# A decoder kernel with a windowed attention stage: TensorE's steps put into a loop, and the order of work within a step changed on ScalarE and VectorE

## The chip, the cores and the metric

The kernel runs on one core of a Trainium2 chip. Its time is the device time of one execution in microseconds. TensorE is called PE below, its weight loads PEld, VectorE DVE, ScalarE ACT, GpSimd POOL and SyncE, which issues the DMAs, SP.

## The reference

The input is 32 sequences of 128 tokens with 128 channels. Two small attention stages come first, self attention (A) and cross attention (B), with 16 heads of 8 channels. Then come six layers of windowed attention and a gated MLP, of which the windowed attention matters here:

```python
def attn_layer(x, Wqkv, qs, ksc, Wo):          # 16 heads of 64, window 32
    q, k, v = split(x @ Wqkv)
    q = l2norm(q) * qs;  k = l2norm(k) * ksc
    q = q * cos * scale + rotate_half(q) * sin * scale
    k = k * cos / scale + rotate_half(k) * sin / scale
    out = local_attention(q, k, v)             # softmax over the own and the previous window
    return out @ Wo
...
x = attn_layer(shift_tokens(x)) + x;  x = ffn_layer(shift_tokens(x)) + x   # six times; each token takes half its channels from the one before
```

## The kernel before

Everything is written by hand: each engine has its own instruction stream, and semaphores order them. A layer's windowed attention is cut into 128 groups (`GROUPS`): 32 sequences by 4 groups of 4 heads. A group goes through a software pipeline, one stage per step, and each engine does in step `j` the stages of several groups at once; the class `WIN` holds how many steps each stage lags behind the projection. Eight steps (`STEPS`) are two sequences. The first five steps of a layer (`FILL`) run while the previous layer's MLP ends, the other 123 are the windowed stage, and eight more drain the pipeline while the MLP begins.

What each engine does in a step, in its program's order:

- PE: projection of q and k into one PSUM bank (L737, three matmuls 128x512; it waits until ACT has squared the group before, `c_sq`), turn of the probabilities (L797), projection of v (L737), four turns of the rotated heads (L730), output projection (L848, two halves; it waits for ACT's copy of the sums, `c_sum`), scores of the group five steps back with their mask (L769, L776), and sums of values (L828) of the group seven steps back, ahead of which stand the waits of `sums_ready`: for the values that DMAs have moved to other partitions (`c_moved`), for DVE's scaling (`c_scaled`) and for ACT's copy (`c_vout`). In every fourth step PE also turns the input of the next sequence (L714, L715).
- DVE: product with the cosines (L1550) and the sines (L1558) from the projection's bank, reciprocal of the sums of exponentials (L1590) and scaling (L1600) of the group six steps back, maximum of the scores (L1582), norms (L1565) and their clamp (L1575) from ACT's squares. In every fourth step, the split step, it also waits for ACT's `xt_high` and makes `xt_low` (L1532), then adds the projected output to `y` (L1607), which PE awaits ahead of the next output projection.
- ACT: copy of values and turned probabilities (L1120), squares (L1100), copy of the turned heads (L1091), four exponentials with their sums (L1109), copy of the value sums (L1129), and in the split step `xt_high` (L1080).
- POOL: sum of the cosine and sine parts (L1269), for each two groups a pow for the norms (L1277), and the two products with it (L1289).

The scores of one step are reduced and exponentiated in the same step; their reciprocal and scaling come in the next. ACT, DVE and POOL run the 123 steps by `windowed`: eleven steps written out, a hardware loop of 13 bodies of eight steps, eight steps written out. In a loop the thresholds of the waits come out of registers. PE runs them by `windowed_straight`, 123 steps written out. The two attention stages run in loops on all engines, PE too.

Of the kernel before, what the change touches and what calls it, by code (L numbers as in the profile page):

```python
# [78 lines left out]
FILL = 5  # L79
# [71 lines left out]
def build(nc, x_in, ctx_in, a_w, a_m, b_wq, b_bq, b_wk, b_bk, b_wv, b_bv, b_wo, b_bo, wqkv, q_scale, k_scale,  # L151
          wo, ln_g, ln_b, w1, b1, w2, b2, const_d, out):
    with ExitStack() as stack:
# [273 lines left out]
        def windowed(eng, step, layer):  # L427

            bodies = GROUPS // STEPS
            for n in range(FILL, 2 * STEPS):  # L430
                step(layer, n // STEPS, n % STEPS)
            with eng.Fori(2, bodies - 1) as it:
                for j in range(STEPS):
                    step(layer, it, j)
            for j in range(STEPS):
                step(layer, bodies - 1, j)

        def windowed_straight(step, layer):

            for n in range(FILL, GROUPS):  # L440
                step(layer, n // STEPS, n % STEPS)

        def middle(eng, mlp_step, layer):

            with eng.Fori(2, NQ // 2) as it:
# [136 lines left out]
        def _(pe):  # L582
# [225 lines left out]
            def sums_ready(layer, it, j):  # L808

                if here(it, j, WIN.value):  # L810
                    jl = (j - WIN.value) % STEPS
                    if jl % 2 == 0:

                        pe.wait_ge(c_moved[jl // 2], 64 * (layer * ENDED + it + (1 if j >= WIN.value else 0)))
                    if here(it, j, WIN.scale):

                        pe.wait_ge(c_scaled, layer * GROUPS + it * STEPS + j - WIN.scale + 1)
                    pe.wait_ge(c_vout, layer * VOUTS + it * STEPS + j + 1)

            def win_sum_values(layer, it, j):  # L820
                if here(it, j, WIN.value):
                    sums_ready(layer, it, j)
                    for n, (lower, width) in enumerate(((0, DH), (DH, PAD), (DH + PAD, PAD))):
                        for e in range(2):
                            for i in range(2):
                                rows = slice(i * KEYS, (i + 1) * KEYS)
                                out_ps = last_sum_ps[i] if last_sum(it, j) else sum_ps[(j - WIN.scale) % 2][:, i, :]
                                last = nc.tensor.matmul(out_ps[e * DH:(e + 1) * DH, lower:lower + width], values_of(j, i, e, n),  # L828
                                                        vout[j][rows, e * P + lower:e * P + lower + width],
                                                        start=True, stop=True, tile_position=(i * KEYS, e * DH))  # L830
                    last.then_inc(c_value, 1)

            def win_project_out(layer, it, j):
                if isinstance(it, int) and it == 0 and j == STEPS - 1:
                    pe.wait_ge(s_wo_in, 16 * (layer + 1))
                if here(it, j, WIN.out):
                    m = layer * GROUPS + it * STEPS + j - WIN.out
                    jl = (j - WIN.out) % STEPS
                    b = it * 2 + (j - WIN.out) // NG
                    if jl % NG == 0:  # L840

                        if has(b - 1):
                            pe.wait_ge(c_yadd, layer * NB + b)
                        pe.wait_ge(c_xsplit, layer * NB + xt_before(b))
                    pe.wait_ge(c_sum, m + 1)
                    for i in range(2):
                        k = 2 * (jl % NG) + i
                        last = nc.tensor.matmul(acc_ps[:, 0:P], prob_t[(j - 1) % 2][:, i, :], wo_sb[:, k * P:(k + 1) * P],  # L848
                                                start=(k == 0), stop=(k == 2 * NG - 1))
                    if jl % NG == NG - 1:  # L850
                        last.then_inc(c_wo, 1)
# [115 lines left out]
                second_inputs(0)  # L967

            def body(layer, last):
                windowed_straight(win_step, layer)  # L970
                drain(layer)
                middle(pe, mlp_step, layer)
                if not last:
                    pe.wait_ge(c_vout, (layer + 1) * VOUTS)
                    pe.wait_ge(c_sum, (layer + 1) * GROUPS)
                    begin(layer + 1)
                mlp_turn(layer, 4, 0)
                mlp_up(layer, 4, 0)
                if not last:
                    pe.wait_ge(s_f_xt, (layer + 1) * NQ)  # L980
                    win_products(layer + 1, 0, 0)
                mlp_down(layer, 4, 0)
                if not last:
                    win_products(layer + 1, 0, 1)
                mlp_up(layer, 4, 1)
                if not last:
                    win_products(layer + 1, 0, 2)
                mlp_down(layer, 4, 1)
                if not last:
                    win_products(layer + 1, 0, 3)  # L990
                mlp_down(layer, 5, 0)
                if not last:
                    win_products(layer + 1, 0, 4)
                    second_inputs(layer + 1)
# [5 lines left out]
        def _(act):  # L1000
# [85 lines left out]
            def win_copy_heads(layer, it, j):  # L1086
                if here(it, j, WIN.turn):
                    g = layer * GROUPS + it * STEPS + j - WIN.turn
                    jl = (j - WIN.turn) % STEPS
                    act.wait_ge(c_heads, g + 1)  # L1090
                    nc.scalar.activation(qk_t[jl % 4][:, :], heads_ps[:, :], ACT.Copy).then_inc(c_qk, 1)  # L1091

            def win_square(layer, it, j):
                if here(it, j, 0):
                    g = layer * GROUPS + it * STEPS + j

                    act.wait_ge(c_sin, g + 1)
                    if has(it * STEPS + j - 1):
                        act.wait_ge(c_nrm2, g)
                    nc.scalar.activation(squares[:, :, :].rearrange("t h d -> t (h d)"), proj_ps[:, :], ACT.Square).then_inc(c_sq, 1)  # L1100
# [11 lines left out]
            def win_copy_values(layer, it, j):  # L1112
                fresh, turned = here(it, j, 0), here(it, j, WIN.probs)
                if fresh or turned:
                    if turned:
                        act.wait_ge(c_pturn, layer * GROUPS + it * STEPS + j - WIN.probs + 1)
                    if fresh:
                        act.wait_ge(c_vproj, layer * GROUPS + it * STEPS + j + 1)
                    cols = slice(0 if turned else 2 * P, 4 * P if fresh else 2 * P)
                    nc.scalar.activation(vout[j][:, cols], value_ps[:, cols], ACT.Copy).then_inc(c_vout, 1)  # L1120
# [10 lines left out]

            def win_copies(layer, it, j):
                win_copy_values(layer, it, j)
                win_square(layer, it, j)
                win_copy_heads(layer, it, j)
                win_exponentials(layer, it, j)
                win_copy_sums(layer, it, j)

# [253 lines left out]
        def _(dve):  # L1392
# [149 lines left out]
            def win_cos(layer, it, j):  # L1542
                if here(it, j, 0):
                    g = layer * GROUPS + it * STEPS + j
                    if has(it * STEPS + j - 2):

                        dve.wait_ge(c_rot, g - 1)
                    dve.wait_ge(c_proj, g + 1)
                    got = proj_ps[:, :].rearrange("t (a h d) -> t a h d", a=2, h=HG)
                    nc.vector.tensor_tensor(by_cos[j % 2][:, :, :, :], got, table(rot_cos, layer).unsqueeze(2).to_broadcast([P, 2, HG, DH]), ALU.mult).then_inc(c_cos, 1)  # L1550
# [34 lines left out]
            def win_recip(layer, it, j):  # L1585
                if here(it, j, WIN.scale):
                    m = layer * GROUPS + it * STEPS + j - WIN.scale
                    jl = (j - WIN.scale) % STEPS
                    dve.wait_ge(c_exp, m + 1)
                    nc.vector.reciprocal(rsum[jl % 2][:, :], psum_raw[jl % 2][:, :]).then_inc(c_rsum, 1)  # L1590
# [16 lines left out]
                    nc.vector.tensor_tensor(seq(y, b), seq(y, b), acc_ps[:, 0:P], ALU.add).then_inc(c_yadd, 1)  # L1607

            def win_step(layer, it, j):
                win_cos(layer, it, j)  # L1610
                win_sin(layer, it, j)
                win_recip(layer, it, j)
                win_scale(layer, it, j)
                win_max(layer, it, j)
                win_norms(layer, it, j)
                win_clamp(layer, it, j)
                win_tok_next(layer, it, j)
                win_split_next(layer, it, j)
                win_add(layer, it, j)
# [224 lines left out]
```

## Time and profile before

| | |
|---|---|
| median of 3 runs | 4238.05 us (4232.95 to 4238.43) |
| the profiled execution's own time | 4238.05 us |
| its span, first to last instruction | 4236.2 us |
| mean granted clock of TensorE | 0.983 |
| busy share of the span: PE, DVE, ACT, POOL | 91%, 78%, 76%, 80% |

The span is what the rows add up to; the 1.85 us around it come on top. The shares are means over stages with different limits. A busy PE is not PE at its peak, since matmuls overlap and their ends are modelled.

### The profile page before, as it was taken

How to read it: one execution, taken by the hardware profiler on the slowest of the kernel's cores; microseconds unless marked ns; L12 is line 12 of the kernel's file. 1: busy time of each engine (PE TensorE's matmuls, PEld its weight loads, DVE VectorE, ACT ScalarE, POOL GpSimd, SP SyncE). 2: the span in 40 equal slices, each digit the busy share in tenths (PEclk: the TensorE clock that was granted, in tenths of full speed). 3: DMA queues.
4: the chain of work that ended last, by engine and by line, in shares of the span. 5: the costliest groups of instructions: out<-in, count | busy, mean ns of one | idle time of the engine just before them, and what ended most of it. 6: DMA issues, size and time to landing. Idle time of an engine off the chain costs nothing.

```text
span 4236.2 us, 163553 instructions
## 1 busy us (share of the span) xinstructions
PE 3855.6 (91%) x61792; PEld 3145.5 (74%) x61792; DVE 3322.2 (78%) x8896; ACT 3215.2 (76%) x11601; POOL 3373.9 (80%) x2461
## 2 busy tenths in 40 slices
PE   7998886999989999889999899999899998999997
PEld 5665664877867777777777777777677777777786
DVE  7998887777777777777777687777777776877775
ACT  6988994888857888758888668887488886688884
POOL 4554447999968999869999689999599997899992
PEclk9999997999999999999999999999999999999999
DMA  3000001111112111111111121111111111111111
GB/s 83 0 0 1 0 0 31 35 37 35 36 37 52 36 36 35 38 52 35 36 35 35 35 55 35 36 36 37 51 37 35 37 35 36 39 35 35 37 35 43
DMA packets 302004, 145.50 MB, mean 34 GB/s; under 512 B 83989, under 2 KB 293779, under 8 KB 301459
## 3 DMA queue, kind: packets, MB, share of 16 engines
q1 hardware_dynamic: 301458, 137.25, 13.4%
q8 instruction: 461, 7.55, 0.8%
q14 instruction: 85, 0.69, 0.1%
HBM read 21.85 MB, written 2.10 MB: 6 GB/s over the span
## 4 chain that ended last, share of the span: by engine, by line
PE 56%; DVE 20%; ACT 11%; issue 10%; POOL 2%; DVEq 1%; SPq 0%; ACTq 0%; DMA 0%; POOLq 0%
PE bank L737 17%; PE bank L848 8%; PE pair L828 6%; PE pair L776 6%; PE bank L730 6%; ACT pair L1109 5%; PE pair L769 5%; PE pair L904 4%; DVE by_sin L1558 3%; PE bank L797 3%; DVE top L1506 3%; DVE top L1582 2%; DVE prob L1600 2%; DVE qk_parts L1481 2%; PE bank L920 1%
## 5 line engine op out<-in xcount | busy, mean ns | idle before, releaser
L1277 POOL TENSOR_TENSOR rnorm<-norm2g,neg_half 128x16 f32<-128x16 f32 x384 | 1115.5, 2905 | 147.1 <-DVE norm2g L1575 146.8
L1109 ACT ACTIVATE pair<-pair,top 128x64 f32<-128x64 f32 x3072 | 885.7, 290 | 265.0 <-DVE top L1582 265.0
L1269 POOL TENSOR_TENSOR rotated<-by_cos,by_sin 128x512 f32<-128x512 f32 x768 | 985.2, 1283 | 70.8 <-DVE by_sin L1558 68.8
L1289 POOL TENSOR_TENSOR rotated<-rotated,rnorm 128x512 f32<-128x512 f32 x768 | 784.9, 1043 | 0.5
L1100 ACT ACTIVATE squares<-bank 128x512 f32<-128x512 f32 x768 | 458.7, 597 | 355.9 <-DVE by_sin L1558 318.9
L737 PE MATMUL bank<-wqkv_high,xt_high 128*128 128x512 f32 (+1 forms) x1536 | 661.7, 431 | 12.7 <-ACT squares L1100 11.6
L1109 ACT ACTIVATION_READ_ACCUMULATOR pair<-pair,top 128x1 f32 x3072 | 638.7, 208 | 0.0
L776 PE MATMUL pair<-qk_t 64*32 64x64 f32 (+1 forms) x18432 | 608.9, 217 | 0.0
L1550 DVE TENSOR_TENSOR by_cos<-bank,rot_cos 128x512 f32<-128x512 f32 x768 | 528.2, 688 | 91.4 <-PE bank L737 64.4
L848 PE MATMUL bank<-wo_sb,prob_t 128*128 128x128 f32 x3072 | 531.4, 296 | 70.6 <-DVE y L1607 40.3
L828 PE MATMUL pair<-vout_all 64*64 64x64 f32 x6096 | 433.9, 227 | 118.3 <-DVE prob L1600 76.5
L1582 DVE TENSOR_REDUCE top<-pair 128x4 f32<-128x256 f32 x768 | 323.8, 422 | 265.8 <-PE pair L776 265.8
L848 PEld LDWEIGHTS bank<-wo_sb,prob_t 128*128 128x128 f32 x3072 | 405.0, 192 | 170.3 <-DVE y L1607 88.0
L1120 ACT ACTIVATE vout_all<-bank 128x512 f32<-128x512 f32 (+1 forms) x810 | 474.7, 586 | 73.0 <-PE bank L737 58.1
L1565 DVE TENSOR_REDUCE norm<-squares 128x8 f32<-128x512 f32 x768 | 519.0, 676 | 10.6 <-ACT squares L1100 10.0
L1558 DVE TENSOR_TENSOR by_sin<-bank,sin_now 128x512 f32<-128x512 f32 x768 | 521.9, 680 | 0.0
L737 PE MATMUL bank<-wqkv_low,xt_high 128*128 128x512 f32 (+1 forms) x1536 | 521.8, 340 | 0.0
L737 PE MATMUL bank<-wqkv_high,xt_low 128*128 128x512 f32 (+1 forms) x1536 | 521.6, 340 | 0.0
L1259 POOL TENSOR_TENSOR kz_parts<-qk_parts,cst 128x512 fp32r<-128x512 f32 x256 | 266.1, 1040 | 307.8 <-DVE qk_parts L1481 307.8
L730 PE MATMUL bank<-cst,rotated 128*128 128x128 f32 x3072 | 464.0, 274 | 0.0
L776 PEld LDWEIGHTS pair<-qk_t 64*32 64x32 f32 (+1 forms) x18432 | 458.3, 116 | 0.0
L1091 ACT ACTIVATE qk_t<-bank 128x512 f32<-128x512 f32 x768 | 455.2, 593 | 1.6 <-PE bank L730 1.6
(151 smaller groups left out, 9004.1 us busy)
## 6 DMA issues: line engine op xcount, KB each, us to landing
vmoved<-vout_all SPq DMA_DIRECT2D x1152, 64.0 KB, 2.1
ctx_all<-vout_all SPq DMA_DIRECT2D x384, 64.0 KB, 2.1
wqkv_sb<-in_L_ffn_Wqkv_dram SPq DMA_DIRECT2D x36, 256.0 KB, 3.9
ctx_all<-y SPq DMA_DIRECT2D x48, 128.0 KB
ctx_all<-y SPq DMA_DIRECT2D x48, 127.0 KB
wo_sb<-in_L_ffn_Wo_dram SPq DMA_DIRECT2D x6, 512.0 KB, 10.2
out_dram<-y SPq DMA_DIRECT2D x8, 256.0 KB, 3.5
w_sb<-in_L_ffn_W_dram SPq DMA_DIRECT2D x6, 341.0 KB, 3.3
```

The source lines that it names most:

```text
L730: last = nc.tensor.transpose(heads_ps[:, k * P:(k + 1) * P], flat[:, k * P:(k + 1) * P], ident)
L737: last = nc.tensor.matmul(dst, a[slot][:, :], w[:, which, cols], start=(n == 0), stop=(n == 2))
L776: last = nc.tensor.matmul(win_ps[jl % 2][lower:lower + n, e, i * KEYS:(i + 1) * KEYS], qk_t[jl % 4][rows, q0:q0 + n], qk_t[jl % 4][rows, k ...
L828: last = nc.tensor.matmul(out_ps[e * DH:(e + 1) * DH, lower:lower + width], values_of(j, i, e, n), vout[j][rows, e * P + lower:e * P + low ...
L848: last = nc.tensor.matmul(acc_ps[:, 0:P], prob_t[(j - 1) % 2][:, i, :], wo_sb[:, k * P:(k + 1) * P], start=(k == 0), stop=(k == 2 * NG - 1))
L1109: last = nc.scalar.activation(at, at, ACT.Exp, bias=top[jl % 2][:, h:h + 1], accum_out=psum_raw[jl % 2][:, h:h + 1])
L1269: nc.gpsimd.tensor_tensor(rotated[j % 4][:, :, :, :], by_cos[j % 2][:, :, :, :], by_sin[j % 2][:, :, :, :], ALU.add).then_inc(c_rot, 1)
L1277: nc.gpsimd.tensor_tensor(rnorm[slot][:, :, :].rearrange("t g n -> t (g n)"), norm2g[slot][:, :, :].rearrange("t g n -> t (g n)"), neg_hal ...
L1289: nc.gpsimd.tensor_tensor(at, at, rnorm[slot][:, i, :].unsqueeze(2).to_broadcast([P, 2 * HG, DH]), ALU.mult).then_inc(c_unit, 1)
L1550: nc.vector.tensor_tensor(by_cos[j % 2][:, :, :, :], got, table(rot_cos, layer).unsqueeze(2).to_broadcast([P, 2, HG, DH]), ALU.mult).then_ ...
L1558: nc.vector.tensor_tensor(rows(by_sin[j % 2]), got, rows(sin_now), ALU.mult).then_inc(c_sin, 1)
L1565: nc.vector.tensor_reduce(pair[:, :, 0:1], squares[:, :, :], AX_X, ALU.add).then_inc(c_nrm2, 1)
```

## The change

PE runs the windowed stage by `windowed`, as the others do: 19 steps of each layer written out, 13 bodies of eight steps in a loop. In the loop the waits of `sums_ready` are made between the two halves of the output projection; in the steps that are written out they stay ahead of the sums. On ACT the copy of the turned heads goes ahead of the square. On DVE reciprocal and scaling go ahead of the products with cosines and sines. No operation on data is added or removed.

```diff
--- before.py
+++ after.py
@@ -435,11 +435,6 @@
             for j in range(STEPS):
                 step(layer, bodies - 1, j)
 
-        def windowed_straight(step, layer):
-
-            for n in range(FILL, GROUPS):
-                step(layer, n // STEPS, n % STEPS)
-
         def middle(eng, mlp_step, layer):
 
             with eng.Fori(2, NQ // 2) as it:
@@ -819,7 +814,8 @@
 
             def win_sum_values(layer, it, j):
                 if here(it, j, WIN.value):
-                    sums_ready(layer, it, j)
+                    if isinstance(it, int):
+                        sums_ready(layer, it, j)
                     for n, (lower, width) in enumerate(((0, DH), (DH, PAD), (DH + PAD, PAD))):
                         for e in range(2):
                             for i in range(2):
@@ -845,6 +841,8 @@
                     pe.wait_ge(c_sum, m + 1)
                     for i in range(2):
                         k = 2 * (jl % NG) + i
+                        if i and not isinstance(it, int):
+                            sums_ready(layer, it, j)
                         last = nc.tensor.matmul(acc_ps[:, 0:P], prob_t[(j - 1) % 2][:, i, :], wo_sb[:, k * P:(k + 1) * P],
                                                 start=(k == 0), stop=(k == 2 * NG - 1))
                     if jl % NG == NG - 1:
@@ -967,7 +965,7 @@
                 second_inputs(0)
 
             def body(layer, last):
-                windowed_straight(win_step, layer)
+                windowed(pe, win_step, layer)
                 drain(layer)
                 middle(pe, mlp_step, layer)
                 if not last:
@@ -1131,8 +1129,8 @@
 
             def win_copies(layer, it, j):
                 win_copy_values(layer, it, j)
+                win_copy_heads(layer, it, j)
                 win_square(layer, it, j)
-                win_copy_heads(layer, it, j)
                 win_exponentials(layer, it, j)
                 win_copy_sums(layer, it, j)
 
@@ -1607,10 +1605,10 @@
                     nc.vector.tensor_tensor(seq(y, b), seq(y, b), acc_ps[:, 0:P], ALU.add).then_inc(c_yadd, 1)
 
             def win_step(layer, it, j):
+                win_recip(layer, it, j)
+                win_scale(layer, it, j)
                 win_cos(layer, it, j)
                 win_sin(layer, it, j)
-                win_recip(layer, it, j)
-                win_scale(layer, it, j)
                 win_max(layer, it, j)
                 win_norms(layer, it, j)
                 win_clamp(layer, it, j)
```

## Rows read from the trace of the kernel before

**Rows 1.** GpSimd's timeline, one loop body of eight steps (start us, us, engine, line, operation; in brackets the idle time before it and what ended it).

```profile
936.00 2.91 POOL L1277 TENSOR_TENSOR rnorm<-norm2g,neg_half 128x16 f32<-128x16 f32 x1 [0.84 <-DVE norm2g L1575]
...
952.00 2.91 POOL L1277 TENSOR_TENSOR rnorm<-norm2g,neg_half 128x16 f32<-128x16 f32 x1 [0.85 <-DVE norm2g L1575]
...
967.58 2.91 POOL L1277 TENSOR_TENSOR rnorm<-norm2g,neg_half 128x16 f32<-128x16 f32 x1 [0.83 <-DVE norm2g L1575]
```

**Rows 2.** The timeline of all engines over a usual step.

```profile
950.94 0.50 PE L737 MATMUL bank<-wqkv_high,xt_high 128*128 128x512 f32 x1
...
951.16 0.29 ACT L1109 ACTIVATE pair<-pair,top 128x64 f32<-128x64 f32 x1 [0.32 <-DVE top L1582]
...
951.75 0.17 DVE L1575 TENSOR_REDUCE norm2g<-norm 128x8 f32<-128x16 f32 x1
...
952.34 0.40 ACT L1129 ACTIVATE prob_t<-pair 128x256 f32<-128x256 f32 x1
...
952.79 0.71 PE L848 MATMUL bank<-wo_sb,prob_t 128*128 128x128 f32 x4
952.79 0.68 DVE L1558 TENSOR_TENSOR by_sin<-bank,sin_now 128x512 f32<-128x512 f32 x1
953.39 0.17 DVE L1590 RECIPROCAL rsum<-psum_raw 128x4 f32<-128x4 f32 x1
953.43 0.24 PE L769 MATMUL pair<-band_b,ident_b 64*32 64x128 bf16 x4
...
953.51 0.60 ACT L1100 ACTIVATE squares<-bank 128x512 f32<-128x512 f32 x1 [0.29 <-DVE by_sin L1558]
953.60 0.42 DVE L1600 TENSOR_TENSOR prob<-pair,rsum 128x256 f32<-128x256 f32 x1
...
954.35 0.42 DVE L1582 TENSOR_REDUCE top<-pair 128x4 f32<-128x256 f32 x1 [0.33 <-PE pair L776]
...
954.55 0.49 PE L737 MATMUL bank<-wqkv_high,xt_high 128*128 128x512 f32 x1
...
954.81 0.29 ACT L1109 ACTIVATE pair<-pair,top 128x64 f32<-128x64 f32 x1 [0.21 <-DVE top L1582]
```

**Rows 3.** Waits over the whole run (us in total, times, longest us).

```profile
DVE xt_low L1532 <- ACT xt_high L1080: 179.9, 180, 1.7
...
PE pair L828 <- DVE prob L1600: 76.5, 168, 0.8
```

**Rows 4.** The timeline around a split step.

```profile
957.07 0.24 PE L769 MATMUL pair<-band_b,ident_b 64*32 64x128 bf16 x4
...
958.56 0.50 PE L737 MATMUL bank<-wqkv_high,xt_high 128*128 128x512 f32 x1
...
960.65 0.68 DVE L1550 TENSOR_TENSOR by_cos<-bank,rot_cos 128x512 f32<-128x512 f32 x1
```

**Rows 5.** The timeline of a drain step, where DVE waits for the exponentials.

```profile
1194.79 0.39 ACT L1129 ACTIVATE prob_t<-pair 128x256 f32<-128x256 f32 x1
1194.94 0.18 DVE L1590 RECIPROCAL rsum<-psum_raw 128x4 f32<-128x4 f32 x1 [0.37 <-ACT pair L1109]
```

**Rows 6.** PE's weight loads, first attention stage: straight code, then inside the loop.

```profile
57.73 0.15 PEld L591 LDWEIGHTS pair<-cst,tok 128*128 128x128 f32 x1
57.97 0.52 PEld L612 LDWEIGHTS bank<-xt,wpad 128*128 128x128 f32 x4
...
85.94 0.14 PEld L591 LDWEIGHTS pair<-cst,tok 128*128 128x128 f32 x1
86.17 0.52 PEld L612 LDWEIGHTS bank<-xt,wpad 128*128 128x128 f32 x4
```

**Rows 7.** The view of line 612, idle before it (us, times).

```profile
  issue: 5.4, 25
```

**Rows 8.** Busy time of each engine (and instructions) in layer 2's windowed stage, 123 steps.

```profile
core 0: us, PE busy (x) PEld busy (x) DVE busy (x) ACT busy (x) POOL busy (x), PEclk, DMA share, GB/s
1301.00:1785.00 484.00, 461.41 (x8709) 383.83 (x8700) 381.81 (x949) 392.84 (x1505) 455.46 (x308) 1.00 0.16 39
```

**Rows 9.** DMA queues of the page.

```profile
q8 instruction: 461, 7.55, 0.8%
```

## The prediction

> **What bounds the kernel now.** I read the list of waits first, then the timeline of VectorE (DVE), ScalarE (ACT), TensorE (PE) and GpSimd (POOL) in the windowed stage. That stage is 123 steps in each of six layers. POOL's pow repeats every four steps, 15.58 us apart in one half of a loop body and 16.00 in the other, which holds DVE's jump back [rows 1]: 31.58 us for eight steps, 3.95 a step, so 6 x 123 x 3.95 = 2913 us of the span. The reader is to see four chains that nearly touch. PE in a usual step has 3.61 us of work from one projection to the next and no gap in it [rows 2]. Once in four steps DVE must wait about 1 us for ACT's `xt_high`, and PE is then held at its sums until DVE's scaling is through [rows 3]. Nothing has much room, so the order on DVE decides.
>
> **Lengths**, start to start, with step starts P counted at PE's projection [rows 2]: P to output projection 1.85; that to the score matmuls 0.64; these to DVE's max 0.92; scores to next P 1.12, and 1.49 in every fourth step, where PE turns an input ahead of it [rows 4]; max to exponentials 0.46; exponentials to ACT's copy of the sums 1.18; sin to the next on DVE 0.60; sin to square 0.72; square to P 0.65 (its 0.60 and 0.05 for the hop, which is 0.04 from max's end to the exponentials); reciprocal to scaling 0.21; scaling to the next on DVE 0.34 (0.42 less the 0.08 by which sin's successor overlaps it); scaling's end to PE 0.06, taken like the other hops. DVE takes up the reciprocal 0.15 after ACT's copy starts, where it has to wait for the exponentials [rows 5]; so exponentials to reciprocal is 1.33. After the split step DVE is free 2.09 after P [rows 4].
>
> **DVE's order (reciprocal and scaling ahead of cos and sin).** Nothing is added. But the reciprocal of a step needs the exponentials of the step before. In a usual step DVE's last work ends at 951.92 and the exponentials allow a reciprocal at 952.34 + 0.15 = 952.49, 0.57 later [rows 2, 5]. So far DVE fills that time with cos and sin; now cos, sin, the square behind them on ACT, and PE's next projection, which waits for that square, are queued behind the exponentials. A chain over two steps appears: exponentials to projection 1.33 + 0.21 + 0.34 + 0.60 + 0.72 + 0.65 = 3.85, projection to exponentials 1.85 + 0.64 + 0.92 + 0.46 = 3.87, together 7.72, or 3.86 a step against PE's 3.61.
>
> **ACT's order (heads ahead of square).** PE's four turns of the heads stand ahead of the output projection (P + 1.85), and the square waits for sin until P + 3.1 to 4.0 (laid out below). The heads copy has the square's shape, 0.60 us, and goes into that idle time: nothing. If the cover were gone it would be 0.60 in each of 738 steps, 443 us. In step 0 ACT has the square behind it at 3.96 + 0.52 = 4.48, and the exponentials can start at 4.50, so these are not pushed.
>
> **PE's wait ahead of the second half of the output projection.** In the loop the waits for scaling, values and moved values stand 1 us earlier. Behind them in PE's queue are half the projection, the scores (for which DVE's max waits), the sums and the next P. With the new DVE order the scaling is mostly there: see below. The moved values were made seven steps before, so their wait is past.
>
> **Four steps laid out** (us from P of the step after a split; each time is the latest of its causes). Step 0: DVE free 2.09, scaling 2.30, PE goes on 2.78, scores 3.12, cos 2.64, sin 3.24, square 3.96, max 4.04, exponentials 4.50; P1 = 3.96 + 0.65 = 4.61. Step 1: reciprocal 5.83, scaling 6.04, cos 6.38, sin 6.98, square 7.70, P2 = 8.35; scores 7.10, max 8.02, exponentials 8.48. Step 2: reciprocal 9.81, scaling 10.02, PE goes on at 10.50, sin 10.96, square 11.68, P3 = 12.33; scores 10.84, max 11.76, exponentials 12.22. Step 3: reciprocal 13.55, sin 14.70, square 15.42; scores 14.82, P4 = 14.82 + 1.49 = 16.31, which PE sets. Against 15.58 that is 0.73 more in four steps. The other half has DVE's jump in both kernels: I leave its 0.42. So 1.46 for each body, and 13 bodies x 6 layers = 78: **114 us**. In the 19 straight steps of each layer PE's wait stays late, the orders are new: 0.15 a step (a little under 0.73 / 4), x 114 = **17 us**.
>
> **PE as a loop.** The attention stage has PE in a loop. A weight load behind a turn starts 0.24 after it in straight code and 0.23 inside the loop's body, so waits on registers cost under 0.01 there; after a jump back PE's loads sat idle 0.216 (5.4 us over 25) [rows 6, 7]. In the new loop PE waits in the step after the jump anyway (2.78 against 1.85 + 0.30), so 0.6 us of a late start is covered: 0. Uncovered it would be 78 x 0.22 = 17 us. There are about eleven register waits in a step; at the 0.01 that the rows can hide, all in series, 104 x 6 x 0.11 = 69 us. I take 0 for the likeliest, as the rows behind queued matmuls show, and keep 69 as the upper end.
>
> The instructions themselves are the open cost. PE runs (8709 + 8700) / 123 = 142 in a step [rows 8], so the new body has over 1130, while an attention body has, by the code's counts, a quarter to a third of that. The whole program fetched 461 blocks in 7.55 MB [rows 9], whose time is 0.8% of 16 engines x 4236 us, 1.2 us each. Whether the body's start is still at hand after a jump no row shows. From below 0; from above two or three blocks in a row, 2.4 to 3.5 us a body less the 0.6 covered: 1.8 to 2.9, x 78 = 140 to 226 us. The rows nearest are the attention loops, which jump in 0.22, so I take 0. The Trainium skill, "Advanced Engine Details and Errata", ISA Cache, gives TensorE 128 KB, lines of 256 instructions, and "Only 2 cache lines!". By the first the whole body stays in, by the second it doesn't while an attention body nearly does; the sum would be 4370 or some 4510 to 4600.
>
> **Sum**: 4236.2 + 114 + 17 = 4367 for the span; the profiled execution took 4238.05, 1.85 around the span, and is itself the median. 4369, rounded to **4370 us**, 3.1% slower.
>
> **Rivals.**
> *PE's loop stalls at its jump or its waits.* The mechanism above. For it: a body far larger than any looped so far. Against it: the attention loops. 4370 + 69 = 4439 with the waits alone, 4510 to 4596 with fetches.
> *Faster: the scaling early lets PE through.* PE idles 76.5 us ahead of its sums for the scaling, 168 times [rows 3]; with the scaling first and nothing else later it would be 4238 - 76 = 4162. It decides at the point where the exponentials are through before DVE is free; they are 0.57 late in the usual step. Only the step after a split fulfils it, and there the square comes 0.7 later instead.
> *No change: the delays fall into idle time.* PE loses 15.58 - 4 x 3.61 = 1.1 us in four steps now, which a chain of 3.86 might use. But 3 x 3.86 + 4.61 = 16.2 is already over 15.58; each step would have to be 0.18 us shorter than I have it. 4238. Half of that is a smaller loss, 4250 to 4300.
>
> **Chances.** As laid out (4300 to 4440) 0.55; PE's loop 0.20 (0.07 waits, 0.13 fetches); a smaller loss 0.10; none 0.06; faster 0.09. Within 0.2% (8.5 us) is about what a measurement tells from no change. Slower 0.85, same 0.06, faster 0.09. The range: 4440 to 4560 takes in the waits and the lower part of the fetches, some 0.14, and 4262 to 4300 some 0.09: 4262 to 4560 holds 0.8. For the likeliest alone 4300 to 4440.
>
> **What would show it.** The POOL pow repeats every 32.6 to 33 us per body instead of 31.58. DVE's reciprocal sits idle 0.4 us or so for the exponentials in three steps of four. PE waits ahead of L737 for ACT's square (0.37, 0.13 and 0.29 in steps 1 to 3) and hardly ahead of its sums. The blocks in the instruction queue fall by more than half if the body stays at hand; if they don't, and PE idles 2 us or more at its first projection in each body, the loop rival holds. I am wrong if the exponentials come before DVE is free: then DVE's reciprocal shows no wait.

## The result, and the profile after

The changed kernel took 4420.87 us (median of 4 runs, 4417.56 to 4424.2) against 4235.81 (4232.95 to 4238.43) for the one before on the same chip: a ratio of 1.0437, with a 95% interval of 1.0419 to 1.0455, or 185 us more. The sign and the range of the forecast held; its size did not: 132 us were forecast. The profiled execution took 4427.8 us with a span of 4426.0.

The head of the page after, and its row of the instruction queue, to read against the table of before and [rows 9]:

```profile
span 4426.0 us, 165249 instructions
PE 3970.7 (90%) x61792; PEld 3172.2 (72%) x61792; DVE 3390.3 (77%) x8896; ACT 3246.4 (73%) x11601; POOL 3398.2 (77%) x2461
...
q8 instruction: 133, 2.18, 0.2%
```

Each engine has the same work and all have lost a little share: no engine became the bound, the steps became longer. GpSimd's timeline, as in [rows 1]:

```profile
1010.76 2.90 POOL L1275 TENSOR_TENSOR rnorm<-norm2g,neg_half 128x16 f32<-128x16 f32 x1 [0.31 <-DVE norm2g L1573]
...
1027.40 2.90 POOL L1275 TENSOR_TENSOR rnorm<-norm2g,neg_half 128x16 f32<-128x16 f32 x1 [0.32 <-DVE norm2g L1573]
...
1044.47 2.90 POOL L1275 TENSOR_TENSOR rnorm<-norm2g,neg_half 128x16 f32<-128x16 f32 x1 [0.32 <-DVE norm2g L1573]
```

16.64 and 17.07 us for four steps, 33.71 for a body of eight, where before it was 31.58. That is 2.13 more, x 78 = 166 us; the other 19 us of the 185 lie in the steps that are written out.

The waits of the changed kernel (what waited, for what; us in all, times, longest), as in [rows 3]:

```profile
ACT squares L1098 <- DVE by_sin L1556: 591.6, 754, 1.8
...
DVE rsum L1588 <- ACT pair L1107: 193.1, 563, 0.5
DVE xt_low L1530 <- ACT xt_high L1078: 176.5, 180, 1.6
...
PEld bank L732 <- ACT squares L1098: 139.9, 452, 1.8
PEld bank L846 <- issue: 122.4, 240, 1.0
...
PEld bank L846 <- ACT vout_all L1118: 106.3, 467, 0.3
```

DVE's reciprocal now waits for the exponentials, 563 times, 0.34 us each: the forecast's chain over two steps. PE waits ahead of its projection for the square. But the last two rows stand at the output projection, and the last is for a thing that the forecast did not lay out: ACT's copy of the values and of the turned probabilities, which are in one bank, 467 times. It is seen in a usual step, here the timeline of all engines from one projection to the next, as in [rows 2]:

```profile
1018.51 0.50 PE L732 MATMUL bank<-wqkv_high,xt_high 128*128 128x512 f32 x1
...
1019.99 0.18 DVE L1588 RECIPROCAL rsum<-psum_raw 128x4 f32<-128x4 f32 x1 [0.32 <-ACT pair L1107]
1020.10 0.62 ACT L1118 ACTIVATE vout_all<-bank 128x512 f32<-128x512 f32 x1
...
1020.28 0.30 PEld L846 LDWEIGHTS bank<-wo_sb,prob_t 128*128 128x128 f32 x2
...
1020.77 0.30 PEld L846 LDWEIGHTS bank<-wo_sb,prob_t 128*128 128x128 f32 x2 [0.19 <-ACT vout_all L1118]
...
1021.19 0.10 PEld L764 LDWEIGHTS pair<-band_b,ident_b 64*32 64x32 bf16 x4
...
1022.11 0.42 DVE L1580 TENSOR_REDUCE top<-pair 128x4 f32<-128x256 f32 x1 [0.28 <-PE pair L771]
1022.51 0.50 PE L732 MATMUL bank<-wqkv_high,xt_high 128*128 128x512 f32 x1
```

What ACT copies at 1020.10 PE made in this same step: the turn of the probabilities and the v projection. The copy ends at 1020.72; the second half of the output projection starts at 1020.77, and the scores, on which max, exponentials and the next reciprocal hang, at 1021.19. That is 2.68 after the projection at 1018.51.

### The profile page after: what moved, and what is told of

Same layout as the page of the kernel before. It is cut to its first block, busy times and chain, and to the rows that moved or that the text cites. A ratio compares the mean times of both kernels' runs of the same rounds, so it can differ in the third digit from the quotient of the medians.

```text
span 4426.0 us, 165249 instructions
## 1 busy us (share of the span) xinstructions
PE 3970.7 (90%) x61792; PEld 3172.2 (72%) x61792; DVE 3390.3 (77%) x8896; ACT 3246.4 (73%) x11601; POOL 3398.2 (77%) x2461
## 3 DMA queue, kind: packets, MB, share of 16 engines
q8 instruction: 133, 2.18, 0.2%
## 4 chain that ended last, share of the span: by engine, by line
PE 37%; DVE 29%; ACT 21%; issue 10%; DVEq 1%; POOL 1%; SPq 0%; ACTq 0%; DMA 0%; POOLq 0%
PE bank L732 11%; ACT pair L1107 11%; PE bank L846 6%; DVE by_cos L1548 6%; DVE by_sin L1556 5%; ACT squares L1098 5%; PE pair L902 4%; PE pair L771 4%; DVE top L1580 4%; PE bank L725 4%; PE pair L764 3%; DVE top L1504 3%; PE bank L792 2%; DVE qk_parts L1479 2%; PE bank L918 2%
## 5 line engine op out<-in xcount | busy, mean ns | idle before, releaser
L846 PE MATMUL bank<-wo_sb,prob_t 128*128 128x128 f32 x3072 | 667.7, 307 | 138.8 <-DVE y L1605 51.9
L846 PEld LDWEIGHTS bank<-wo_sb,prob_t 128*128 128x128 f32 x3072 | 453.7, 191 | 311.7 <-issue 122.4
L1107 ACT ACTIVATION_READ_ACCUMULATOR pair<-pair,top 128x1 f32 x3072 | 625.1, 203 | 0.0
L824 PE MATMUL pair<-vout_all 64*64 64x64 f32 x6096 | 454.0, 226 | 40.0 <-issue 40.0
```

The source lines that it names most:

```text
L1107: last = nc.scalar.activation(at, at, ACT.Exp, bias=top[jl % 2][:, h:h + 1], accum_out=psum_raw[jl % 2][:, h:h + 1])
```

## The experiments

Each is compared with the kernel before on the same chip. The edits are to the kernel before where nothing else is said. `ended(it)` is true in the drain alone. The output projection is in 120 of the 123 steps of a layer (not in the first three, while the pipeline fills), so a wait between its halves is in 120 steps too, 720 in all.

### The orders alone

PE stays written out, with its waits ahead of the sums; ACT and DVE get the new orders.

```diff
                 win_copy_values(layer, it, j)
-                win_square(layer, it, j)
                 win_copy_heads(layer, it, j)
+                win_square(layer, it, j)
...
-                win_cos(layer, it, j)
-                win_sin(layer, it, j)
                 win_recip(layer, it, j)
                 win_scale(layer, it, j)
+                win_cos(layer, it, j)
+                win_sin(layer, it, j)
```

> PE stays written out, its wait for the scaling stays ahead of the sums; only DVE's order (reciprocal and scaling first) and ACT's (heads ahead of square) are new. If the chain over two steps through the exponentials is what costs, all 738 steps are longer by 0.15 to 0.18 us: 4236 + 111 to 133 = 4347 to 4369. If the loss comes from PE's loop or from the wait in the middle of its output projection, this kernel is near the one before: under 4280.

Measured: 4331.09 us (4325.17 to 4340.76), ratio 1.0218 (1.0198 to 1.0238), 93 us more: half of the loss, with no loop and no early wait, and 16 us less than the least that was expected. PE's projections of eight steps, from its timeline, and the weight loads of the second half of one output projection and of the scores behind it:

```profile
1000.54 0.48 PE L737 MATMUL bank<-wqkv_high,xt_high 128*128 128x512 f32 x1
1005.12 0.50 PE L737 MATMUL bank<-wqkv_high,xt_high 128*128 128x512 f32 x1 [0.54 <-ACT squares L1100]
1008.80 0.50 PE L737 MATMUL bank<-wqkv_high,xt_high 128*128 128x512 f32 x1
...
1012.69 0.50 PE L737 MATMUL bank<-wqkv_high,xt_high 128*128 128x512 f32 x1 [0.34 <-ACT squares L1100]
1016.55 0.50 PE L737 MATMUL bank<-wqkv_high,xt_high 128*128 128x512 f32 x1
1021.47 0.50 PE L737 MATMUL bank<-wqkv_high,xt_high 128*128 128x512 f32 x1 [0.90 <-ACT squares L1100]
1025.24 0.50 PE L737 MATMUL bank<-wqkv_high,xt_high 128*128 128x512 f32 x1 [0.22 <-ACT squares L1100]
...
1027.18 0.30 PEld L848 LDWEIGHTS bank<-wo_sb,prob_t 128*128 128x128 f32 x2
1027.60 0.10 PEld L769 LDWEIGHTS pair<-band_b,ident_b 64*32 64x32 bf16 x4
```

Four steps without DVE's jump take 16.01 us and the four with it 16.36 (GpSimd's pow repeats after 32.37), so the body lost 0.79. PE waits for the square, as in the chain. The second half of the output projection starts 1.94 after the projection (1027.18 - 1025.24) and the scores 2.36 after it (1027.60), where the forecast's chain had 2.49.

This body is one of layer 1. By the same trace a body of layers 2 to 6 takes 32.53, except three in layer 5 and three in layer 6, which take 34.1. In these TensorE's clock was not granted in full, here in one of them beside the body above (window, its length, busy time and instructions of PE, PEld, DVE, ACT and POOL, granted clock, DMA share, GB/s):

```profile
3248.03:3282.13 34.10, 31.18 (x569) 26.21 (x568) 25.73 (x62) 25.64 (x100) 29.71 (x21) 0.95 0.14 33
1001.40:1033.77 32.37, 29.54 (x570) 24.84 (x569) 25.81 (x62) 25.89 (x100) 29.73 (x21) 1.00 0.14 33
```

Six such bodies are 9 us. The four runs lie in two pairs, 4325 and 4326 with a mean granted clock of 0.983 and 0.982, 4336 and 4341 with 0.979. So by the faster pair 88 us are the orders' own, and the 93 has some 5 us of the clock in it.

### One order without the other

DVE's order alone, and ACT's order alone (the halves of the diff above).

> Only DVE's order is new (reciprocal and scaling first). ACT still copies the heads behind the square, and the square now waits for a sin that is 0.5 to 0.7 us later, so the exponentials fall behind both copies: sin + 0.72 + 0.52 + 0.50 against max + 0.46. The two-step chain grows by about 0.5 to 0.7 in each second step: 0.3 to 0.5 us a step over 738 steps, 4460 to 4610. If the orders don't depend on each other, it is as orders_only, 4331.

> Only ACT's order is new (heads ahead of square). With cos and sin first on DVE, the square is ready as ACT ends the values in usual steps, and PE's next projection waits for it with 0.6 us to spare; POOL and the exponentials see the same end of the pair. No change: within 10 us of before. If ACT's order has a cost of its own, 20 us or more over before.

Measured: DVE's alone 4617.88 us (4616.29 to 4619.59), ratio 1.0902 (1.0883 to 1.092), 382 us more, 8 over the most that was expected. ACT's alone 4235.78 (4233.73 to 4238.9), ratio 1.0001 (0.9991 to 1.0011): nothing. So ACT's order costs nothing under either of DVE's, but under DVE's new one it saves 287 us (4618 - 4331). The waits of the kernel with DVE's order alone:

```profile
ACT squares L1100 <- DVE by_sin L1558: 1004.0, 768, 2.3
...
DVE rsum L1590 <- ACT pair L1109: 352.4, 564, 0.8
```

and its timeline of ACT and DVE from one step's exponentials to the next:

```profile
1023.19 0.30 ACT L1109 ACTIVATE pair<-pair,top 128x64 f32<-128x64 f32 x1
...
1024.52 0.18 DVE L1590 RECIPROCAL rsum<-psum_raw 128x4 f32<-128x4 f32 x1 [0.78 <-ACT pair L1109]
...
1025.67 0.68 DVE L1558 TENSOR_TENSOR by_sin<-bank,sin_now 128x512 f32<-128x512 f32 x1
...
1026.39 0.60 ACT L1100 ACTIVATE squares<-bank 128x512 f32<-128x512 f32 x1 [1.14 <-DVE by_sin L1558]
1026.88 0.59 ACT L1091 ACTIVATE qk_t<-bank 128x512 f32<-128x512 f32 x1
1027.36 0.30 ACT L1109 ACTIVATE pair<-pair,top 128x64 f32<-128x64 f32 x1
```

Each of these waits for the one above it. It is a circle of one step: exponentials to reciprocal 1.33, to sine 1.15, to square 0.72, to the copy of the heads 0.49, to the next exponentials 0.48, together 4.17 us a step. With the copy ahead of the square its 0.48 drops out of the circle, 3.69 are left, and the chain over two steps is the longer one. The steps around a split are longer than the circle. So the square's wait covers the copy of the heads, as forecast, and it is DVE's order that needs ACT's.

### The early wait, without the loop

PE written out with constants in all waits, the waits of `sums_ready` between the halves of the output projection in all 120 steps that have one, and the new orders (these stand as above).

```diff
                 if here(it, j, WIN.value):
-                    sums_ready(layer, it, j)
+                    if ended(it) or not here(it, j, WIN.out):
+                        sums_ready(layer, it, j)
...
+                        if i and not ended(it):
+                            sums_ready(layer, it, j)
```

> As orders_only, and in all written-out steps too PE waits for scaling, values and moved values between the halves of its output projection; no loop on PE, all its waits on constants. If the wait's place makes up what the changed kernel lost beyond the forecast (185 us against 132), this comes out at 4400 to 4425, like the changed kernel or a little over it since 114 more steps have it. If the loop (register waits, the jump, its instructions) makes it up, this is like orders_only, 4350 to 4370.

Measured: 4456.05 us (4454.51 to 4458.91), ratio 1.0516 (1.0499 to 1.0534): 125 us over the orders alone, without any loop. That is 31 us over the most that was expected, so the wait's place costs more than the text above gave it. The same with one wait, that for ACT's copy of the values, moved from `sums_ready` to `win_sum_values`, ahead of the sums:

```diff
-                    pe.wait_ge(c_vout, layer * VOUTS + it * STEPS + j + 1)
...
+                    pe.wait_ge(c_vout, layer * VOUTS + it * STEPS + j + 1)
```

> As straight_orders_mid_wait, but the wait for ACT's copy of the values goes back ahead of the sums; scaling and moved values stay in the middle. If the values are what holds the second half in three of four steps (0.1 to 0.17 us each), this is 30 to 60 us faster than straight_orders_mid_wait; if the cost is only that PE's second half has to start anew behind any wait, the two are within 15 us.

Measured: 4365.86 us (4363.22 to 4367.11), ratio 1.0299 (1.0282 to 1.0316). The one wait is worth 90 us, 0.12 a step, more than expected; what is left of the early wait is 35 us (4366 - 4331). These are the scaling's, for which the second half now waits in a usual step too:

```profile
1014.29 0.50 PE L737 MATMUL bank<-wqkv_high,xt_high 128*128 128x512 f32 x1 [0.15 <-ACT squares L1103]
...
1015.86 0.42 DVE L1603 TENSOR_TENSOR prob<-pair,rsum 128x256 f32<-128x256 f32 x1
...
1016.34 0.30 PEld L851 LDWEIGHTS bank<-wo_sb,prob_t 128*128 128x128 f32 x2
1016.75 0.10 PEld L769 LDWEIGHTS pair<-band_b,ident_b 64*32 64x32 bf16 x4
```

The scaling ends at 1016.28 and the second half starts at 1016.34, 2.05 after the projection against 1.94 with the orders alone, and the scores come later with it. PE's waits at the output projection, with the values' wait early:

```profile
PEld bank L851 <- DVE prob L1603: 120.3, 360, 0.7
...
PEld bank L851 <- issue: 103.3, 361, 1.0
```

and with it late:

```profile
PEld bank L851 <- DVE prob L1603: 73.7, 175, 0.7
...
PEld bank L851 <- issue: 6.5, 8, 1.0
```

This is a case of a releaser named wrongly. The early version's rows name DVE's scaling 360 times and "issue" 361 times, and neither names the values; but only the values' wait was moved, and with it went all but 8 of the "issue" waits and half of those put down to DVE.

### Is it holding, or is it a wait?

The kernel before, with one more wait between the halves, the one for the scaling that PE has made already in the same step, ahead of its turn of the probabilities. It is always met.

```diff
+                        if i and not ended(it) and here(it, j, WIN.probs):
+                            pe.wait_ge(c_scaled, layer * GROUPS + it * STEPS + j - WIN.probs + 1)
```

> The kernel before with one more wait between the halves of the output projection, on a scaling that PE has already waited for in the same step, so it is always met. If PE's second half starts anew behind any wait, each step gets up to 0.1 to 0.15 us longer, 70 to 110 us in 738 steps. If only a wait that holds PE costs, no change: within 10 us of before.

Measured: 4235.58 us (4233.33 to 4237.55), ratio 1.000 (0.999 to 1.0009). A met wait between two halves costs nothing, 720 times over. What costs is that PE is held there. This is shown for one wait on one semaphore; two or three in a row, all met, were not tried.

### The loop by itself

The changed kernel with PE's 104 loop steps written out: the same orders, waits early in those 104 steps and late in the other 19, all constants. The diff is against the kernel before and leaves out the orders, which are as above.

```diff
+            def in_body(it):
+                return 2 <= it < GROUPS // STEPS - 1
...
-                    sums_ready(layer, it, j)
+                    if not in_body(it):
+                        sums_ready(layer, it, j)
...
+                        if i and in_body(it):
+                            sums_ready(layer, it, j)
```

> The changed kernel with PE's steps written out in place of the loop: the orders are new, and PE waits in the middle of its output projection in just those 104 steps of a layer that the loop makes, all thresholds constants. What differs from the changed kernel is the loop alone. From orders_only (0.126 us a step) and straight_orders_mid_wait (0.296 a step) it should take 4236 + 624 x 0.296 + 114 x 0.126 = 4435. If the loop costs nothing, it is within 15 us of the changed kernel's 4421; if waits on registers or jumps cost 69 us or more, it is at 4350 or below.

Measured: 4432.52 us (4429.43 to 4434.18), ratio 1.0466 (1.0451 to 1.048). This is all of the change but the loop, and it is 12 us slower than the changed kernel, not faster. So the loop, its jump and its register waits together, costs nothing. GpSimd's pow repeats after 33.77 here and 33.71 there in layer 1, and after 33.93 and 33.80 in layer 5. The trace shows one difference, in a usual step of this kernel:

```profile
1018.18 0.62 ACT L1126 ACTIVATE vout_all<-bank 128x512 f32<-128x512 f32 x1
...
1018.91 0.30 PEld L854 LDWEIGHTS bank<-wo_sb,prob_t 128*128 128x128 f32 x2 [0.25 <-DVE prob L1606]
```

The copy of the values ends at 1018.80 and the second half starts 0.11 later; in the loop it was 0.05 (1020.72 to 1020.77). Why PE takes up its work sooner in the loop stays open. PE's loop with late waits, or alone with the old orders, was not tried.

### The early wait with the old orders

The changed kernel, its two orders turned back.

> The changed kernel with the old orders on DVE and ACT: PE in the loop, waiting in the middle of its output projection. There the scaling comes after cos and sin, at P + 1.00 + 0.60 + 0.60 + 0.21 + 0.42 = P + 2.83, so PE's scores start at P + 3.3 and the next P at 4.4 at the earliest, up to 4.9 when the exponentials fall behind the heads copy: 0.48 to 0.95 more in 624 steps, 4236 + 300 to 590 = 4540 to 4830. If DVE's new order is a loss by itself with no bond to PE's wait, taking it back gives a time under the changed kernel's 4421, near 4236 plus the loop's cost.

Measured: 5026.3 us (5013.68 to 5028.65), ratio 1.1861 (1.1842 to 1.1881), 790 us more; 4830 was the most expected. Its waits:

```profile
DVE top L1580 <- PE pair L771: 1030.0, 725, 2.3
ACT pair L1107 <- DVE top L1580: 1002.8, 731, 8.1
...
PE bank L846 <- DVE prob L1598: 584.0, 595, 1.7
```

Within one step PE's scores wait for the scaling, the scaling stands behind cos and sin of the same step's projection, and DVE's max waits for the scores. So with this PE order the new orders gain 605 us; with PE's old one they lose 93. A body of eight steps at full clock takes 40.5 to 40.9 us here, by GpSimd's pow, against 31.6 before: 1.1 us a step more, where 0.95 was the most expected. The clock adds to it, as it falls in many bodies here. These are four steps at full clock, in which PE is busy for 16.08 of 19.88 us, and the next four, in the form of the rows under "The orders alone":

```profile
1016.15:1036.03 19.88, 16.08 (x290) 12.77 (x284) 12.46 (x32) 12.81 (x49) 14.68 (x11) 1.00 0.11 26
1036.03:1058.35 22.32, 18.69 (x290) 15.13 (x284) 12.57 (x32) 12.80 (x49) 14.91 (x11) 0.85 0.10 24
```

Of the 2.44 us between them about 0.4 are DVE's jump. Over the whole run the mean granted clock is 0.95 to 0.96 here and 0.98 in the kernel before and in the changed one, so a part of the 605 us, too, is the clock's.

### What held both kernels: the input of the next sequence

DVE's wait for `xt_high` did not move (179.9 us before, 176.5 after). ACT makes `xt_high` behind its exponentials although it hangs on none of them. It was moved ahead of them, in the kernel before and in the changed one (there in its own order of the copies); and in a third kernel, the one before with both, PE's turn of the next input (`win_turn_next`, the last lines of the diff) was also put ahead of the sums; the steps of the windowed stage ask for it there by the flag `turn`.

```diff
-                win_copies(layer, it, j)
+                win_copy_values(layer, it, j)
+                win_square(layer, it, j)
+                win_copy_heads(layer, it, j)
                 win_copy_next(layer, it, j)
+                win_exponentials(layer, it, j)
+                win_copy_sums(layer, it, j)
...
                 win_lower_scores(layer, it, j)
+                if turn:
+                    win_turn_next(layer, it, j)
                 win_sum_values(layer, it, j)
...
-                win_products(layer, it, j)
-                win_turn_next(layer, it, j)
+                win_products(layer, it, j, True)
```

> The kernel before, with ACT's xt_high in the split step ahead of the exponentials in place of behind the copy of the sums. DVE then makes xt_low about 1 us earlier, and PE is not held at its sums in the step after. If this 1 us of DVE's wait in every fourth step is what the stage loses, the four steps take 0.6 to 0.8 us less: 185 x 0.6 to 0.8 = 110 to 150 us faster, 4090 to 4130. If POOL bounds the stage, no more than 30 us come back.

> As xt_early, and PE turns the input of the sequence after next ahead of its sums, so that ACT needn't wait 0.4 us for it ahead of the exponentials. If ACT's exponentials wait for that turn in xt_early, 15 to 30 us less than xt_early; if not, the same.

> The changed kernel with ACT's xt_high ahead of the exponentials. Before, this took away 125 us. In the changed kernel steps 1 to 3 after a split are bound by the chain through the exponentials and only the split step's successor (4.60 us) gains, and the exponentials that xt_high delays are on the chain now: 40 to 100 us, 4320 to 4380. If the two losses simply add, 125 us, 4296.

Measured: 4111.13 us (4105.39 to 4112.99), ratio 0.9704 (0.9688 to 0.972); with the turn early too **4091.38 us** (4090.27 to 4095.37), ratio 0.9663 (0.9646 to 0.9679), the best kernel here; in the changed kernel 4317.08 (4315.39 to 4319.72), ratio 1.0194 (1.0178 to 1.021), 104 us under it and 3 under the least that was expected. In all three DVE's wait for `xt_high` is gone (5.7, 4.3 and 4.3 us in all). The gain is 125 us under the old order and 104 under the new one, so this wait and the change's loss are two things in the main, with some 20 us in common. GpSimd's timeline of the best kernel:

```profile
932.81 2.90 POOL L1282 TENSOR_TENSOR rnorm<-norm2g,neg_half 128x16 f32<-128x16 f32 x1
...
962.63 2.90 POOL L1282 TENSOR_TENSOR rnorm<-norm2g,neg_half 128x16 f32<-128x16 f32 x1
```

962.63 - 932.81 = 29.82 us for eight steps. The view by windows has PE busy in all of them and POOL in 29.54:

```profile
932.81:962.63 29.82, 29.82 (x570) 25.19 (x569) 24.98 (x64) 25.69 (x100) 29.54 (x22) 1.00 0.16 38
```

PE and GpSimd are both full now. Which of them bounds the steps, or both, was not tested.

## Why the prediction was right in direction and short in size

**DVE's order, the chain over two steps: right, and slightly over-sized.** The waits forecast are there: the reciprocal for the exponentials (0.41, 0.32 us in the steps at 1016.00 and 1019.99, "0.4 or so" forecast), the projection for the square, and hardly any at the sums. Taken alone the orders cost 93 us, 0.126 a step, where the chain of 3.86 gave 0.15 to 0.18. The link that was too long is projection to scores: 2.49 taken from the step before the change, 2.36 measured with the late wait (the kernel before had 2.36 as well, in the step after a split, 947.43 to 949.79). With 0.13 less in the link, 7.72 for two steps becomes 7.59, and 7.57 was measured (12.15 - 4.58).

**ACT's order: nothing, right in the sum, but only half seen.** With DVE's old order it is worth nothing, for the reason given (4235.78). With the new one it isn't nothing: it saves 287 us. The four steps laid out have that gain in them, since nothing stands between square and exponentials there, but the prediction looked only for what the order could cost.

**PE's wait ahead of the second half of the output projection: this is the step that failed.** The prediction costed it as a hold for the scaling in step 0 ("PE goes on 2.78") and added nothing elsewhere; it named the waits for values and moved values and laid out neither the first nor its time. The moved values are indeed old. But the values are copied by ACT out of PE's projection of the same step, behind its v projection; the copy ended 2.21 after the step's start above, when the second half would already have begun (1.94). PE is held, goes on at 2.26, and its scores come at 2.68: 0.32 later than with the orders alone. One turn of the chain over two steps has the scores once (P1 to P3: 7.88 us against 7.57), and P4, which PE sets, comes 4.16 after P3 against 3.86, so the step is some 0.16 longer. That is about what was measured: 4432.5 - 4331.1 = 101 us over 624 steps is 0.16, and the changed kernel's body is 1.34 over that of the orders alone, 0.17 a step. By the pair of kernels in which this wait alone moves, 90 of 125 us are the values'. The other 35 are the scaling's, which the prediction took to be "mostly there": in usual steps too it holds PE for 0.11.

Two sizes in it were off as well. The prediction had 0.34 from the second half to the scores (0.64 less 0.30), and it is 0.42, held or not: the 0.30 is how long two weight loads take, but the second half starts 0.23 after the first (1026.95 and 1027.18 with the orders alone). And by its own times PE's wait for the square in step 3 is 12.33 - 11.96 = 0.37, not 0.29.

The four steps laid out, against both traces (us from the P after a split, in the half without DVE's jump):

| | P1 | P2 | P3 | P4 |
|---|---|---|---|---|
| forecast | 4.61 | 8.35 | 12.33 | 16.31 |
| orders alone (from 1000.54) | 4.58 | 8.26 | 12.15 | 16.01 |
| after (from 1010.03) | 4.60 | 8.48 | 12.48 | 16.64 |

Between the second and third rows stands the mid-projection wait. From P2 on the forecast lies between them, which is luck: its too long 2.49 stood for a part of the 2.68 that it did not have. The body term was 1.46 x 78 = 114 and measured 2.13 x 78 = 166. The term for the straight steps, 17, measured 19 (185 - 166).

**The signs it named.** GpSimd's pow was to repeat after 32.6 to 33 us: it is 33.71, and 32.37 with the orders alone. (The pow is done every two steps; the rows shown leave out each second one, and the prediction speaks of every four.) PE's waits for the square were to be 0.37, 0.13 and 0.29: with the orders alone they are 0.54, none and 0.34. DVE's wait for the exponentials and the fall of the instruction blocks came as said. The forecast took that wait to be 0.57 from the end of DVE's clamp, and overlooked that once in four steps one more instruction follows (L1526, 951.99 to 952.28 in its step); in the changed kernel the wait is 0.32 there and 0.41 and 0.43 in the steps around it.

**PE as a loop: nothing, right.** The changed kernel is 12 us faster than its written-out twin. The instruction blocks fell from 461 to 133 [rows 9], as was to be seen if the body stays at hand, and none is fetched while the loop turns (below). With that the rival of fetches (4510 to 4596) and that of register waits (4439) are out. Had I taken either for the missing 53 us, the number would have fitted and the cause been wrong; the twin is what tells them apart.

**The faster rival is out**: the scaling came early, but the early wait put the values in its place, and cos and sin went behind the exponentials. **No change is out** by the orders alone.

In terms that add up: orders 93, mid-projection wait in the loop steps 101, loop -12 (4420.9 - 4432.5), together 183 of 185 with the fractions; the other 2 are what the kernel before differed by between the sets of runs (4237.85 beside the orders alone, 4235.81 beside the change). The 93 has some 5 us of the clock in it, and the 101 is short by as much.

## What to carry to other kernels

When a wait is moved up an engine's queue, look up for each semaphore in it who signals, from which step's data and when in the step; "several waits, one matters" is a guess until each has a time beside the new place. Here a wait that is met cost nothing, and one that holds cost its delay once for every turn of the chain that runs through it, so look at what stands right behind it. An instruction that hangs on nothing of the work ahead of it in its queue (here `xt_high` behind four exponentials) is worth looking for first: moving it gave 3.0% where the change lost 4.4%. And of two reorderings one can be worth nothing by itself and 287 us beside the other, so try them apart and together.

## What the runs showed of the hardware that was not expected

A semaphore wait that is already met, between two matmuls that write one PSUM bank, cost nothing measurable in 720 places (ratio 1.000, 0.999 to 1.0009). One that holds cost the hold and no restart: from the second half's weight load to that of the scores it is 0.42 us after a hold (1020.77 to 1021.19) and without one (1027.18 to 1027.60).

A loop of eight steps on TensorE, over 1130 instructions by [rows 8], ran no slower than the same steps written out, with a third of the instruction blocks (133 against 461, 2.18 MB against 7.55). No body of the loop fetches a block by the queue that these counts are of, q8. Of the DMA queues between 800 and 1200 us, in layer 1's loop, the changed kernel has these two alone, and the kernel before has the third as well:

```profile
q1 hardware_dynamic: 27415, 12.48, 13.1%
q14 instruction: 3, 0.02, 0.0%
...
q8 instruction: 57, 0.93, 1.0%
```

Of what the Trainium skill states in "Advanced Engine Details and Errata", ISA Cache, this agrees with 128 KB on TensorE in lines of 256 instructions; by "Only 2 cache lines!" the body's start would have to come anew in each turn, and these counts speak against it for this loop.
